# Attention and soft mixture of experts on one core: the order of queries, norms, gk, Gram products and of attention's end

## The chip, the cores and the metric

The kernel runs on one core of one Trainium2 chip. The metric is the device time of one execution in microseconds (us). Engines are named PE (TensorE; PEld is its weight load), DVE (VectorE), ACT (ScalarE), POOL (GpSimd) and SP (SyncE).

## The reference

Eight batches of 512 tokens with 256 features go through two blocks. The first is an attention whose rows of scores are divided by their own length, not put through a softmax; the second a soft mixture of 8 experts with 128 slots each.

```python
dots = einsum('bhid,bhjd->bhij', q, k)            # 16 heads of 16
norm = sqrt(sum(dots * dots, axis=-1, keepdims=True))
attn = dots / maximum(norm, EPS) * norm_g + norm_b
out  = einsum('bhij,bhjd->bhid', attn, v)         # then w_out, b_out
...
logits   = einsum('bnd,esd->bnes', xn, sn)        # rmsnorm of tokens and slots
dispatch = softmax(logits, axis=1)                # over tokens
combine  = softmax(logits.reshape(b, n, e * s), axis=-1)
slots = einsum('bnd,bnes->besd', xn, dispatch)
eo    = gelu(slots @ w1 + b1) @ w2 + b2           # per expert
out   = einsum('bmd,bnm->bnd', eo, combine)
...
x = x + layernorm(attention(layernorm(x)))
x = x + layernorm(moe(layernorm(x)))
```

## The kernel before

Each engine has its instruction stream written out by hand, with semaphores between them; an engine works through its stream in order, so the order of the calls is the schedule.

Since the scores are not put through a softmax, attention is computed without them: from the Gram matrix G = xn^T xn of a batch (256 x 256), gk = G Wk^T, head products gk^T with Wk and Wv (two matrices per head, cut out by a mask), and then these times q. The squared norm of a row of scores is q^T (K^T K) q. Products are made in three passes of rounded operands: each operand is split into a high part (ACT rounds it, `round_...`) and a low part (DVE or POOL subtracts the high part, `rest_of_...`), and PE multiplies high with high, high with low and low with high (`PASSES`). For batches from 3 on the Gram matrix is symmetric by construction (`symmetric(b)`): PE multiplies half of the high part (`xn_half`, made by POOL in `halve_xn`) and the low part with the high part, and the transpose is added afterwards.

The attention of one batch overlaps three batches: `attention(b)` is the front of batch b (Gram, queries, gk, heads), the back of batch b - 1 (heads times q, norms, scaling, projection) and the end of batch b - 2 (layernorm of the projection, residual). On PE one such step of some 16 us runs in this order, with the line at which its matmuls stand in the profile: Gram of x (L864), heads times q (L951), transposes of Gram (L873), queries of half 0 (L936, six matmuls in two parts) around the norms (L965) and the transpose of the norms (L975), the first three matmuls of the queries of half 1 (L936), value sums in odd batches (L913), gram_times_k (L886), spread_norms of both halves (L981), the last three matmuls of the queries (L936), head_products (L897), projection (L990).

What PE's steps wait for around the change:
- `head_products` waits for gk_split: DVE's `rest_of_gk` (L2179) behind ACT's `round_gk` (L1444).
- `spread_norms` transposes the inverse norms, which ACT spread out as roots (`root_norm`, L1465). DVE's `scale_o` (L2209) multiplies with them, ACT's `round_oT` (L1477) makes the high part and adds the value sums, DVE's `rest_of_oT` (L2214) the low part; `projection` waits for the latter per half.
- `gram_of_x` of the next batch waits for xn_split (DVE's `rest_of_xn`, L2131) and, if symmetric, for xn_halved (POOL's `halve_xn`, L718); both follow ACT's `round_xn` (L1385), which waits for the last piece of DVE's `norm_x` (L2110).
- `heads_times_q` waits for heads_ready (`keep_heads`, L2161 and L2164) and for proj_ready (`keep_proj`, L2226), and keep_proj for ACT's squares of x2 (L1509).

DVE's order in the same step, from the norms on: clamp_norm (L2194), invert_norm (L2203), pieces of add_proj (L2239) and norm_x (L2110), keep_sums, scale_o 0, rest_of_gk, scale_o 1, the last quarter of norm_x, rest_of_oT 0 and 1, rest_of_xn, keep_heads, then keep_proj of the next step. In batch 7 (`before_y`) there is no next x, and `make_y(0)` (L2362) stands between rest_of_gk and scale_o 1.

After batch 7's front, `last_back_and_first_weights` does its back together with the MoE weights of batch 0: logits (L1068) of the 8 experts, kept and scaled by DVE (`keep_logits`, L2391), exponentials on ACT (L1648), the inverse of the sum (`invert_sum`, L2420) on DVE, the division on POOL (L755), transposes on PE (`transpose_dispatch`, L1078), high part on ACT (`round_dispatch`, L1660), low part on DVE (`rest_of_dispatch`, L2425), and `fill_slots` (L1094). y is the normed x2 (`make_y`, L2362), its high part `round_y` (L1641) on ACT and its low part `rest_of_y` (L762) on POOL. In `weights_of(1, second=True)` DVE's `shift_of_tokens` (L2431, L2437) makes the row minimum of batch 0, which PE spreads in `spread_shift` (L1114).

Of the kernel before, what the change touches and what calls it, by code (L numbers as in the profile page):

```python
# [13 lines left out]
def attention_then_soft_moe(nc, x, x_t, slots_t, wqkv_t, wout_t, bout, norm_g, norm_b, gamma, slot_gamma,  # L14
# [7 lines left out]
    NT = N // P  # L22
    KD = D // P
# [33 lines left out]
    with ExitStack() as ctx:  # L57
# [173 lines left out]
        x2_loaded = sem("x2_loaded")  # L231
# [483 lines left out]
        def _(pool):  # L715
# [53 lines left out]
                    .then_inc(w2_centred, 1)  # L769

            def weights_of(b, centre=False):
                y_at = (3, 4) if is_batch(b, 0) else (4, 6)
                for m in range(E):
                    if m in y_at:
                        rest_of_y(b, y_at.index(m))
                    normalise_dispatch(b, m)
                    if centre and (b, m) in OUT_ROW_AT:
                        centre_out_rows(OUT_ROW_AT.index((b, m)))
# [57 lines left out]
        def _(pe):  # L836
# [3 lines left out]
            def gram_of_x(b, first):  # L840

                if first:
                    pe.wait_ge(half_split, 1)
                else:
                    pe.wait_ge(qT_ready, b * KD)
                    if is_batch(b, 1):
                        pe.wait_ge(half_split, 2)
                        pe.wait_ge(gram_split, 1)
                    else:
                        pe.wait_ge(xn_split, b + 1)  # L850
                    if is_batch(b, 2):
                        pe.wait_ge(heads_ready, b)
                if symmetric(b):
                    pe.wait_ge(xn_halved, b - THIRD + 1)
                    steps = [(t, i, rhs) for t in range(NT) for i, rhs in ((0, xn_half[:, t, :]), (1, xn_r[:, 0, t, :]))]
                else:
                    steps = [(t, i, xn_r[:, j, t, 0:D if j else DZ]) for t in range(NT) for i, j in PASSES]
                for m in (1, 0) if symmetric(b) else (0, 1):
                    if symmetric(b) and m == 0:
                        pe.wait_ge(heads_ready, b)  # L860
                    for n, (t, i, rhs) in enumerate(steps):
                        if (first or is_batch(b, 1)) and m == 0 and n == len(steps) // 2:
                            pe.wait_ge(xn_split, b + 1)
                        last = pe.matmul(gram_bank(b, m)[:, 0:rhs.shape[-1]], xn_r[:, i, t, m * P:(m + 1) * P],  # L864
                                         rhs, start=(n == 0), stop=(n == len(steps) - 1), skip_group_check=True)
                last.then_inc(gram_in_psum, 1)
# [129 lines left out]
            def attention(b, odd, it=0, back=True, first_back=False, second_back=False, before_y=False):  # L996


                gram_of_x(b, not back)
                if back:  # L1000
                    heads_times_q(b - 1, first_back)
                if symmetric(b):
                    transpose_gram(b)
                if back:
                    queries(b, odd, it, 0, end=3)
                    norms(b - 1, None if odd and not is_batch(b, 1) else sums_through(b - 1, True, it))
                    queries(b, odd, it, 0, 3)
                    transpose_norms(b - 1, first_back)
                    queries(b, odd, it, 1, end=3)
                    if odd:  # L1010
                        value_sums(b)
                else:
                    queries(b, odd, it, 0)
                gram_times_k(b)
                if back:
                    for h in range(KD):
                        spread_norms(b - 1, h)
                    queries(b, odd, it, 1, 3)
                else:
                    queries(b, odd, it, 1)  # L1020
                    value_sums(b)
                head_products(b)
                if before_y:
                    transpose_y(0, 0, first=True, to=0)
                if back:
                    projection(b - 1)
# [313 lines left out]
        def _(sc):  # L1340
# [346 lines left out]
            def last_back_and_first_weights():  # L1687

                b = B - 1
                square_proj(b - 1)  # L1690
                root_proj(b - 1)
                for h in range(KD):
                    keep_o(b, h, False)
                keep_norms(b)
                square_x2(b - 1, 0, 2)
                for h in range(KD):
                    root_norm(b, h)
                square_x2(b - 1, 2, NT)
                root_x2(B // 2, B - 1)
                for h in range(KD):  # L1700
                    round_oT(b, False, True, 0, h)
                for m in range(RING):
                    exp_dispatch(0, m, True)
                for k in range(KD):
                    round_y(0, k, True)
                round_dispatch(0, 0, True)
                exp_dispatch(0, 4, True)
                round_dispatch(0, 1, True)
                round_dispatch(0, 2, True)
                exp_dispatch(0, 5, True)  # L1710
                round_dispatch(0, 3, True)
                exp_dispatch(0, 6, True)
                round_dispatch(0, 4, True)
                round_yT(1, first=True)
                exp_dispatch(0, 7, True)
                round_dispatch(0, E - 3, True)
# [282 lines left out]
        def _(dve):  # L1999
# [248 lines left out]
            def attention(b, odd, it=0, front=True, following=True, back=True, end=True, first_back=False,  # L2248
# [50 lines left out]
                    add_proj(b - 2, 3, NT)  # L2299
                if following and symmetric(b):  # L2300
                    norm_x(b + 1, NT // 2, NT - 1)
                if back:
                    scale_o(b - 1, 0)
                if following and not back:
                    invert_x_std(b + 1)
                    norm_x(b + 1, 0, NT // 2)
                if front:
                    rest_of_gk(b)
                if before_y:
                    make_y(0, False)  # L2310
# [1 line left out]
                    norm_x(b + 1, NT // 2, NT)  # L2312
                if back:
                    scale_o(b - 1, 1)
                if following and symmetric(b):
                    norm_x(b + 1, NT - 1, NT)
                if back:
                    for h in range(KD):
                        rest_of_oT(b - 1, not odd, h)
                if front and not back:  # L2320
                    rest_of_second()
                    dve.wait_ge(consts_loaded, 16 * N_CONSTS)
# [29 lines left out]
                dve.wait_ge(y_step, 4 * n + 4)  # L2352
                v.tensor_tensor(sc_y[:, cols], length, inv_dev, ALU.mult).then_inc(y_scaled, 1)

            def make_y(b, free=True):
                dve.wait_ge(x2_loaded, 16 * (b + 1))
                dve.wait_ge(y_scaled, 1)
                if free:
                    dve.wait_ge(y_split, (b - 1) * KD)
                for t in range(NT):  # L2360
                    at = b * NT + t
                    last = v.tensor_scalar(y_of(b)[:, t, :], x2[:, t, :], mv_x[:, ds(at, 1), 0:1].rearrange(  # L2362
                        "p a c -> p (a c)"), sc_y[:, ds(at, 1)], ALU.subtract, ALU.mult)
                last.then_inc(y_ready, 1)

            def rest_of_yT(b, k, at=6):
                dve.wait_ge(yT_hi, b * KD + k + 1)
# [72 lines left out]
            def last_back_and_first_weights():  # L2440
# [14 lines left out]
                keep_logits(0, 3, True)  # L2455
                for h in range(KD):
                    rest_of_oT(b, True, h)
                invert_sum(0, 0)
                make_y(1, False)
                invert_sum(0, 1)  # L2460
                keep_logits(0, 4, True)
                invert_sum(0, 2)
                keep_logits(0, 5, True)
                invert_sum(0, 3)
                keep_proj(b, False)
                rest_of_dispatch(0, 0)
# [19 lines left out]
            def weights_of(b, second=False, last=False):  # L2486
# [5 lines left out]
                for m in range(E):  # L2492
                    keep_logits(b, m, False, second)
                    if second and m == 0:
                        rest_of_dispatch(b - 1, E - 2)
                    if m:
                        invert_sum(b, m - 1)
                    if second and m == 1:
                        shift_of_tokens(b - 1, second)
                    if m == 1:  # L2500
                        rest_of_dispatch(b - 1, E - 1)
                    if m == E - 1 and not last:
                        for k in range(KD):
                            rest_of_yT(b + 1, k)
                    for n in SECOND_SHIFT[m] if second else [m + 1] if m + 1 < E else []:
                        shift_combine(b - 1, n, second)
                    if second and m == 3:
                        scale_y(1, B // 2, B - 1)
                    if is_batch(b, 3) and m % 2:
                        add_proj(B - 1, m // 2, m // 2 + 1)  # L2510
                    if is_batch(b, 5) and m == 4:
                        scale_y(2, B - 1, B)
                    if m:
                        fold_min(b, m, False)
                    if m >= 2:
                        rest_of_dispatch(b, m - 2)
                    if m == 5 and not last:
                        make_y(b + 1)
# [365 lines left out]
```

## Time and profile before

| | us |
|---|---|
| median of 3 executions | 809.77 |
| lowest, highest | 808.77, 810.43 |
| the profiled execution | 808.82 |
| its span | 807.0 |

Over the span PE is busy 98% (PEld 86%), DVE 86%, ACT 80%, POOL 24%. The clock granted to PE is 0.999 of full speed. Attention takes the first 150 us or so, the MoE weights until about 375 us, the experts until about 700 us, the combination the rest. The chain that ended last is PE for 75% of the span and DVE for 4%. A busy PE is not PE at its peak: matmuls overlap, and their ends are modelled, so the distance of starts is what the timeline tells safely. In the timeline several like instructions stand in one row (xN), whose start is that of the first.

### The profile page before, as it was taken

Reading aid. Unit: us, or ns where it says so; the run is one execution under the profiler, and the core shown is the slowest. Engines: PE = TensorE matmul, PEld = TensorE weight load, DVE = VectorE, ACT = ScalarE, POOL = GpSimd, SP = SyncE. Lnnn points to the kernel's source line nnn. Section 1 sums busy time; section 2 is a strip of 40 time slices with the busy share of each in tenths; the row PEclk is TensorE's granted clock in tenths of the full one; section 3 lists DMA queues with packets and bytes.
Section 4 is the critical chain, followed back from the end, with each engine's and each line's share of the span. In section 5 each row is a group of like instructions: output and inputs, shape, how many; then the busy total and the mean of one; then the engine's idle time right before and its main releaser. Section 6 shows DMA issues by size and latency. Waiting matters only on the chain.

```text
span 807.0 us, 16641 instructions
## 1 busy us (share of the span) xinstructions
PE 793.0 (98%) x5162; PEld 691.5 (86%) x5162; DVE 691.4 (86%) x1343; ACT 641.7 (80%) x1296; POOL 194.5 (24%) x238
## 2 busy tenths in 40 slices
PE   8999999999999999999999999999999999999997
PEld 8767776777878888878989999999999999999997
DVE  8889998899999999898768888888888888488776
ACT  5888887856887887788578988888898988777775
POOL 0322230313322344353211404041414131000000
PEclk9999999999999999999999999999999999999999
DMA  9322411112223343225003030202102020376893
GB/s 301 136 79 80 142 66 54 53 52 93 79 105 122 135 148 105 78 80 209 1 1 105 1 105 1 104 0 63 41 28 76 1 103 0 113 252 206 272 299 111
DMA packets 55012, 80.70 MB, mean 100 GB/s; under 512 B 3248, under 2 KB 33840, under 8 KB 54832
## 3 DMA queue, kind: packets, MB, share of 16 engines
q1 hardware_dynamic: 54960, 80.07, 29.6%
q8 instruction: 25, 0.41, 0.2%
q14 instruction: 27, 0.22, 0.1%
HBM read 54.89 MB, written 25.17 MB: 99 GB/s over the span
## 4 chain that ended last, share of the span: by engine, by line
PE 75%; DVE 4%; ACT 1%; issue 1%; POOL 0%; DVEq 0%; ACTq 0%; POOLq 0%
PE bank L1209 23%; PE bank L1253 17%; PE bank L1318 11%; PE bank L1094 9%; PE bank L1068 8%; PE bank L1201 3%; PE bank L1078 3%; DVE run_min L2405 1%; PE bank L1058 1%; DVE disp_r L2425 1%; DVE comb L2414 1%; DVE neg_lt L2391 1%; PE bank L1114 0%; PE bank L1104 0%; ACT squared L1991 0%
## 5 line engine op out<-in xcount | busy, mean ns | idle before, releaser
L1209 PEld LDWEIGHTS bank<-w_r,act_r 128*128 128x128 f32 x1536 | 199.2, 190 | 11.3 <-issue 1.0
L1209 PE MATMUL bank<-w_r,act_r 128*128 128x256 f32 x1536 | 202.7, 282 | 0.0
L1094 PE MATMUL bank<-disp_r,y_r 128*128 128x512 f32 x384 | 103.4, 406 | 0.6 <-DVE disp_r L2425 0.4
L1068 PE MATMUL bank<-yT_r,snT 128*128 128x512 f32 x384 | 100.2, 396 | 0.6 <-DVE slots_eo L2391 0.6
L2641 DVE TENSOR_TENSOR act_r<-act,act_r 128x512 fp32r<-128x512 f32 x112 | 83.6, 753 | 18.5 <-ACT act_r L1819 18.3
L1318 PE MATMUL bank<-eo_r,comb_r 128*128 128x258 f32 x768 | 92.1, 282 | 0.0
L1318 PEld LDWEIGHTS bank<-eo_r,comb_r 128*128 128x128 f32 x768 | 92.0, 189 | 0.0
L1253 PE MATMUL bank<-snT,w_op 128*128 128x512 f32 x336 | 87.7, 395 | 0.2 <-DVE act L2635 0.2
L1068 PEld LDWEIGHTS bank<-yT_r,snT 128*128 128x128 f32 x384 | 71.4, 188 | 18.2 <-DVE slots_eo L2391 1.3
L1094 PEld LDWEIGHTS bank<-disp_r,y_r 128*128 128x128 f32 x384 | 67.7, 188 | 13.3 <-DVE disp_r L2425 1.0
L1819 ACT ACTIVATE act_r<-act 128x512 fp32r<-128x512 f32 x112 | 70.9, 633 | 10.1
L1648 ACT ACTIVATE disp<-neg_lt,neg_max 128x512 f32<-128x512 f32 x56 | 40.5, 723 | 38.1 <-DVE neg_lt L2391 38.0
L755 POOL TENSOR_SCALAR disp<-disp,rz_disp 128x512 f32<-128x512 f32 x56 | 40.1, 716 | 124.7 <-DVE rz_disp L2420 124.7
L1253 PEld LDWEIGHTS bank<-snT,w_op 128*128 128x128 f32 x336 | 59.5, 189 | 10.3 <-DVE act L2635 0.6
L1253 PE MATMUL bank<-w_first,w_op 128*128 128x512 f32 x252 | 67.5, 394 | 0.0
L807 POOL TENSOR_TENSOR w_sum<-stage 128x128 f32<-128x128 f32 x28 | 14.6, 522 | 205.6 <-DMA stage<-in_w 118.9
L2635 DVE TENSOR_TENSOR act<-bank,act 128x512 f32<-128x512 f32 x56 | 38.6, 689 | 14.4 <-PE bank L1253 12.7
L1253 PEld LDWEIGHTS bank<-w_first,w_op 128*128 128x128 f32 x252 | 43.7, 190 | 6.2 <-DVE act L2635 0.2
L2425 DVE TENSOR_TENSOR disp_r<-bank,disp_r 128x512 fp32r<-128x512 f32 x64 | 43.5, 682 | 5.1 <-ACT disp_r L1660 4.7
L1812 ACT ACTIVATE act<-act,b_sb 128x512 f32<-128x512 f32 x56 | 40.1, 716 | 9.6 <-DVE act L2635 8.0
L1675 ACT ACTIVATE comb<-comb,zero_col 128x512 f32<-128x512 f32 x64 | 45.3, 714 | 2.2 <-DVE comb L2414 2.1
L2391 DVE TENSOR_SCALAR_CACHE_REDUCE neg_lt<-bank,se_scale 128x512 f32<-128x512 f32 x56 | 41.6, 742 | 3.8 <-DVE comb L2414 2.7
(237 smaller groups left out, 1622.6 us busy)
## 6 DMA issues: line engine op xcount, KB each, us to landing
combine_scratch<-comb SPq DMA_DIRECT2D x64, 256.0 KB, 2.0
stage<-in_w SPq DMA_DIRECT2D x16, 1024.0 KB, 5.3
stage<-combine_scratch SPq DMA_DIRECT2D x4, 2048.0 KB, 9.0
snT<-combine_scratch SPq DMA_DIRECT2D x4, 2048.0 KB, 9.4
slots_eo<-in_x_t SPq DMA_DIRECT2D x8, 512.0 KB, 5.6
x_scratch<-stage SPq DMA_DIRECT2D x8, 512.0 KB, 3.3
x<-x_scratch SPq DMA_DIRECT2D x8, 512.0 KB, 4.5
x_d<-x_scratch SPq DMA_DIRECT2D x8, 512.0 KB, 9.7
```

The costliest lines, as they stand in the source:

```text
L755: nc.gpsimd.tensor_scalar(dispatch(b, m), dispatch(b, m), dispatch_cols(b, m)[2], 1.0, ALU.mult, ALU.mult).then_inc(disp_normed, 1)
L1068: last = pe.matmul(bank[m % 2][:, :], snT[:, i, k, m * S:(m + 1) * S], yT_r[:, j, k, :], start=(n == 0), stop=(n == len(steps) - 1))
L1094: last = pe.matmul(bank[4 + k][:, :], y_r[:, i, t, k * P:(k + 1) * P], disp_r[h][:, j, t, :], start=(n == 0), stop=(n == len(fill_steps) - 1))
L1209: done = pe.matmul(bank[BH + 2 * f + c // 2][:, (c % 2) * D:(c % 2 + 1) * D], act_r[:, tile, a, c * S:(c + 1) * S], w2_r[:, w, j, :], star ...
L1253: done = pe.matmul(target[:, :], w1_op[:, g % 2, a, LEFT_AT[n], :], slot_operand(n)[:, c, :], start=(n in (0, 3) and s == 0), stop=(s == 2 ...
L1318: done = pe.matmul(bank[4 * u + t][:, 0:DZ], comb_r[:, m % RING, i, t * P:(t + 1) * P], eo_r[u][:, j, m, :], start=(m == 0 and n == 0), st ...
L1648: act_fn(dispatch(b, m), neg_logits(b, m), ACT.Exp, bias=least, scale=-1.0, accum_out=total).then_inc(disp_exp, 1)
L1675: act_fn(comb[:, m % RING, :], comb[:, m % RING, :], ACT.Exp, bias=zero_col[:], scale=-1.0)\
L1819: act_fn(act_r[:, tile, 0, :], kept_tile(g, tile), ACT.Copy).then_inc(h_hi, 1)
L2391: v.tensor_scalar(neg_logits(b, m), bank[m % 2][:, :], se_scale[:, m:m + 1], None, ALU.mult, ALU.min, accum_out=dispatch_cols(b, m)[0]).th ...
L2425: v.tensor_tensor(disp_r[h][:, 1, :, cols], bank[2 + m % 2][:, :].rearrange("p (t s) -> p t s", t=NT), disp_r[h][:, 0, :, cols].bitcast(F3 ...
L2641: v.tensor_tensor(act_r[:, tile, 1, :], kept_tile(g, tile), act_r[:, tile, 0, :].bitcast(F32), ALU.subtract).then_inc(h_split, 1)
```

## The change

Five places change; no instruction is added but a wait, and none is taken away:

1. PE, attention: `queries(b, odd, it, 1, 3)` goes ahead of the two `spread_norms`.
2. DVE, attention: `rest_of_gk` goes ahead of `scale_o` 0 (it stood behind it), and `rest_of_oT` 0 ahead of the last quarter of `norm_x`.
3. PE, Gram matrix of symmetric batches: for each half the four products of the low part come first, then the four with xn_half; the wait for xn_halved stands ahead of the fifth matmul.
4. First weights: DVE takes keep_logits 4 and the first half of `make_y(1)` ahead of invert_sum 0, and keep_logits 5 ahead of invert_sum 2; ACT rounds dispatch 0 ahead of y, and the second half of y behind the exponential of 4; POOL's rest_of_y of batch 0 stands ahead of experts 4 and 5 in place of 3 and 4.
5. Second weights, DVE: shift_of_tokens goes ahead of keep_logits 1 in place of behind invert_sum 0.

```diff
-                y_at = (3, 4) if is_batch(b, 0) else (4, 6)
+                y_at = (4, 5) if is_batch(b, 0) else (4, 6)
...
-                    pe.wait_ge(xn_halved, b - THIRD + 1)
-                    steps = [(t, i, rhs) for t in range(NT) for i, rhs in ((0, xn_half[:, t, :]), (1, xn_r[:, 0, t, :]))]
+                    steps = [(t, 1, xn_r[:, 0, t, :]) for t in range(NT)] + [(t, 0, xn_half[:, t, :]) for t in range(NT)]
...
+                        if symmetric(b) and m == 1 and n == NT:
+                            pe.wait_ge(xn_halved, b - THIRD + 1)
...
                 gram_times_k(b)
                 if back:
+                    queries(b, odd, it, 1, 3)
                     for h in range(KD):
                         spread_norms(b - 1, h)
-                    queries(b, odd, it, 1, 3)
...
-                for k in range(KD):
-                    round_y(0, k, True)
                 round_dispatch(0, 0, True)
+                round_y(0, 0, True)
                 exp_dispatch(0, 4, True)
+                round_y(0, 1, True)
                 round_dispatch(0, 1, True)
...
+                if front and back:
+                    rest_of_gk(b)
                 if back:
                     scale_o(b - 1, 0)
...
-                if front:
+                if front and not back:
                     rest_of_gk(b)
...
                 if back:
                     scale_o(b - 1, 1)
+                if back:
+                    rest_of_oT(b - 1, not odd, 0)
                 if following and symmetric(b):
                     norm_x(b + 1, NT - 1, NT)
                 if back:
-                    for h in range(KD):
-                        rest_of_oT(b - 1, not odd, h)
+                    rest_of_oT(b - 1, not odd, 1)
...
-            def make_y(b, free=True):
+            def make_y(b, free=True, begin=0, end=NT):
...
+                keep_logits(0, 4, True)
+                make_y(1, False, 0, NT // 2)
                 invert_sum(0, 0)
-                make_y(1, False)
+                make_y(1, False, NT // 2, NT)
                 invert_sum(0, 1)
-                keep_logits(0, 4, True)
+                keep_logits(0, 5, True)
                 invert_sum(0, 2)
-                keep_logits(0, 5, True)
                 invert_sum(0, 3)
...
                     if second and m == 0:
                         rest_of_dispatch(b - 1, E - 2)
+                        shift_of_tokens(b - 1, second)
                     if m:
                         invert_sum(b, m - 1)
-                    if second and m == 1:
-                        shift_of_tokens(b - 1, second)
```

## Rows read from the trace of the kernel before

**Rows 1.** Stretches of 20 us: PE, PEld, DVE, ACT, POOL busy (count), clock, DMA, GB/s

```profile
80.00:100.00 20.00, 19.18 (x150) 15.37 (x149) 18.05 (x43) 16.14 (x40) 4.84 (x4) 1.00 0.41 129
...
160.00:180.00 20.00, 18.86 (x96) 15.26 (x97) 19.22 (x45) 11.84 (x25) 4.18 (x5) 1.00 0.08 28
```

**Rows 2.** List of waits: us in total, times, longest

```profile
PE bank L897 <- DVE gk_r L2179: 2.9, 7, 0.6
```

**Rows 3.** Timeline, all engines, batch 5: start, us, line, tiles, [idle before]

```profile
94.06 1.68 PE L886 MATMUL bank<-wqkv_r,gram_r 128*128 128x256 f32 x12
...
95.58 1.03 PE L981 MATMUL bank<-ident,qGq 128*128 128x128 f32 x8
...
95.83 0.60 ACT L1444 ACTIVATE gk_r<-bank 128x512 fp32r<-128x512 f32 x1 [0.73 <-PE bank L886]
96.31 0.69 DVE L2209 TENSOR_TENSOR o_n<-bank,o_n 128x512 f32<-128x512 f32 x1 [0.50 <-PE bank L981]
...
96.37 0.94 PE L936 MATMUL bank<-xT_r,wqkv_r 128*128 128x512 f32 x3
...
96.92 0.68 DVE L2179 TENSOR_TENSOR gk_r<-bank,gk_r 128x512 fp32r<-128x512 f32 x1
...
97.09 0.72 ACT L1477 ACTIVATE oT_r<-o_n,vb 128x512 fp32r<-128x512 f32 x1 [0.17 <-issue]
...
97.66 1.70 PE L897 MATMUL bank<-wqkv_r,gk_r 128*128 128x256 f32 x12 [0.35 <-DVE gk_r L2179]
98.11 0.40 DVE L2110 TENSOR_SCALAR xn<-slots_eo,mv,rstd 128x256 f32 x1
...
98.44 1.44 DVE L2214 SCALAR_TENSOR_TENSOR oT_r<-o_n,vb,oT_r 128x512 fp32r<-128x512 f32 x2
98.92 1.04 ACT L1385 ACTIVATE xn_r<-xn 128x1024 fp32r<-128x1024 f32 x1
...
99.23 3.14 PE L990 MATMUL bank<-wout_r,oT_r 128*128 128x256 f32 x24
```

**Rows 4.** Timeline of PE, batch 6: heads times q, gram_times_k, projection

```profile
104.37 1.95 PE L951 MATMUL bank<-qT,heads 64*64 64x512 f32 x16
...
109.76 1.70 PE L886 MATMUL bank<-wqkv_r,gram_r 128*128 128x256 f32 x12
...
115.21 3.12 PE L990 MATMUL bank<-wout_r,oT_r 128*128 128x256 f32 x24
```

**Rows 5.** Timeline of DVE and of ACT, batch 6

```profile
102.61 1.29 DVE L2226 TENSOR_TENSOR stage<-bank,stage 128x512 f32<-128x512 f32 x2 [0.54 <-ACT squares L1509]
...
112.21 0.68 DVE L2209 TENSOR_TENSOR o_n<-bank,o_n 128x512 f32<-128x512 f32 x1
...
111.56 0.60 ACT L1444 ACTIVATE gk_r<-bank 128x512 fp32r<-128x512 f32 x1
...
114.81 1.05 ACT L1385 ACTIVATE xn_r<-xn 128x1024 fp32r<-128x1024 f32 x1
```

**Rows 6.** Timeline of PE: norms of batch 7

```profile
124.08 0.64 PE L965 MATMUL bank<-qGq,head_sel 128*32 128x128 f32 x16 [0.58 <-DVE qGq L2186]
```

**Rows 7.** Timeline of DVE, then of PE, first and second weights

```profile
150.68 0.16 DVE L2420 RECIPROCAL rz_disp<-z_disp 128x1 f32<-128x1 f32 x1 [1.26 <-ACT slots_eo L1648]
...
168.99 0.74 DVE L2391 TENSOR_SCALAR_CACHE_REDUCE neg_lt<-bank,se_scale 128x512 f32<-128x512 f32 x1
...
169.73 0.67 DVE L2431 TENSOR_REDUCE tok_min<-bank 128x4 f32<-128x512 f32 x1
...
153.31 1.66 PE L1068 MATMUL bank<-yT_r,snT 128*128 128x512 f32 x6 [0.49 <-DVE slots_eo L2391]
...
155.99 0.63 PE L1078 MATMUL bank<-ident,slots_eo 128*128 128x128 f32 x4 [0.58 <-DVE disp_r L2425]
...
171.39 0.50 PE L1114 MATMUL bank<-diag,ones_r 128*128 128x512 f32 x1 [1.14 <-DVE diag L2437]
...
186.99 1.66 PE L1094 MATMUL bank<-disp_r,y_r 128*128 128x512 f32 x6 [0.40 <-DVE disp_r L2425]
```

More of the change, by code:

```diff
@@ L2353, in scale_y @@
                 v.tensor_tensor(sc_y[:, cols], length, inv_dev, ALU.mult).then_inc(y_scaled, 1)
-            def make_y(b, free=True):
[L2356 to L2360, printed above, removed]
+            def make_y(b, free=True, begin=0, end=NT):
+                if begin == 0:
+                    dve.wait_ge(x2_loaded, 16 * (b + 1))
+                    dve.wait_ge(y_scaled, 1)
+                    if free:
+                        dve.wait_ge(y_split, (b - 1) * KD)
+                for t in range(begin, end):
                     at = b * NT + t
@@ L2363, in make_y @@
                         "p a c -> p (a c)"), sc_y[:, ds(at, 1)], ALU.subtract, ALU.mult)
-                last.then_inc(y_ready, 1)
+                if end == NT:
+                    last.then_inc(y_ready, 1)
             def rest_of_yT(b, k, at=6):
```

## The prediction

> **What bounds the kernel now.** I read the table of stretches first. In attention (the first 160 us) the columns to compare are PE, DVE and ACT: of 20 us, matmul is busy 19.18, DVE 18.05, ACT 16.14 [rows 1]. PE is the bound by its busy time, but DVE is close behind it, so an order that makes DVE idle at a bad place can take over. In the stage of the first MoE weights (160 to 180 us) DVE is the fuller one, 19.22 against 18.86 [rows 1]. Then the list of waits: PE waited 7 times for the low part of gk, 2.9 us in all [rows 2]. That is the wait that the change aims at, once per batch from 1 to 7. Then the timeline of one batch's end, which shows what is late next. All times below are those of the profiled execution (span 807.0 us, 808.82 us in all), which is 0.95 us under the median of 809.77.
>
> **Attention, the part that is aimed at.** In batch 5 gram_times_k starts at 94.06. The spread of the norms follows at 95.58, the last three query steps at 96.37, head_products at 97.66 after a wait for DVE, and the projection at 99.23 [rows 3]. The new order on PE is query steps, spread, heads.
> - *Heads.* ACT's high part of gk is done at 95.83 + 0.60 = 96.43. DVE now takes the low part at once, 96.50 to 97.18, so that heads can start at 97.24 in place of 97.66: 0.42 us earlier. PE itself has the queries (96.37 to heads' slot at 97.14: 0.77 for three steps) and the spread (95.58 to 96.37: 0.79) behind it at 97.14, so only 0.1 of the wait stays. Seven times 0.4 to 0.6 would be about 3.4 us.
> - *What is late next: the projection.* It needs spread, scale_o, round_oT and rest_of_oT of head group 0, one after the other on PE, DVE, ACT, DVE. From the start of the spread to scale_o are 96.31 - 95.58 = 0.73; scale_o takes 0.69; ACT takes over 0.09 later (97.09 against 97.00) and needs 0.72; then, by the nearest row, about 0.13 until DVE's rest_of_oT (the same as from the fourth transpose to scale_o), 0.74 for it, and 0.05 to PE [rows 3]. That is 3.15 from the spread's start. The spread now starts 1.52 + 0.77 after gram_times_k, so the projection can't start sooner than 2.29 + 3.15 = 5.44 after gram_times_k. Before it started 5.17 after it in batch 5 (and much the same in 1 and 3), and 5.45 in batch 6 (and 2 and 4) [rows 3, 4]. So the wait doesn't go; it moves from heads to the projection, and costs 0.3 us in batches 1, 3 and 5 and nothing of its own in 2, 4 and 6. The old slack of that chain was 0.5 (in batch 5 rest_of_oT could have followed round_oT at 97.94 but started at 98.44, behind other work of DVE), and the move takes 0.77.
> - *The last quarter of norm_x.* On DVE it stood between scale_o 1 and rest_of_oT 0, in a hole; now it stands behind rest_of_oT 0, which waits for ACT. Counted from the moment F at which DVE is free for scale_o 0 (112.21 in batch 6), ACT began round_xn at 114.81, F + 2.60 [rows 5]. Now it is rest_of_gk 0.60, scale_o 0.69, 0.08, round_oT 0.72, 0.11, rest_of_oT 0.69 to the next start, norm_x 0.40, 0.06: F + 3.35. So round_xn comes 0.75 later in each of batches 3 to 6. In batch 3, as in the like batch 5, where scale_o was set by PE's spread, the spread's delay is added in part: 99.83 against 98.92, 0.91.
> - *Does that lateness matter?* It does if ACT and DVE have no slack behind it. ACT goes from round_xn through the copies and squares without a hole to the squares that free proj; DVE waits 0.54 for these before keep_proj at 102.61 [rows 5]; the gram's copies and low parts and the norms' reciprocals and roots follow in a row, up to gk's high part at 111.56, which begins 0.10 before the roots' end [rows 5]. On PE the same lateness comes back through proj_ready (keep_proj ends at 102.61 + 1.29 = 103.90, heads times q starts at 104.37 [rows 4, 5]: slack 0.4) and gram_split (a like slack). In batch 4 PE, 0.28 late by itself, can start gram_times_k 0.57 late, but gk's high part is 0.92 late; the projection follows it, 0.9 late. From then on the ring ACT-DVE-PE sets the period and each batch adds 0.75. In batch 7 PE already waited 0.58 for DVE's qGq [rows 6], so there PE takes over the whole lateness.
> - *Batch 7's end* has no norm_x. The make_y between the scalings hides most of the reorder; scale_o 1 comes about 0.15 later, behind gk and y.
> - *Gram's low products first.* They need no xn_half, which POOL makes 2.08 us long behind round_xn; the wait moves 4 matmuls (0.48 us) later. Before, POOL was just in time. With round_xn later, this hides 0.48 of a lateness of about 0.6; PE waits 0.1 to 0.25 and then again for proj_ready, so it neither adds to the sum nor takes from it. Without this edit 0.3 us per batch would come on top.
>
> Sum for attention: batch 1, 0.3; batch 3, 0.91; batches 4 to 6, 3 x 0.75 = 2.25; batch 7, 0.15. That is +3.6 us. Batch 1's 0.3 stays, since everything of batch 2 stands behind it. Bounds of the latencies that I took from neighbours (0.05 to 0.2 for ACT to DVE) move it by 0.3.
>
> The Trainium skill, "VectorE: DVE Perf Modes", section "The DRAIN you can't avoid", says that the next DVE op does not start until the pipe is empty. The trace speaks against it here: rest_of_gk starts 0.61 after a scale_o of 0.69 [rows 3]. By the page the 0.60 steps above would be 0.68, and the sum some 0.3 us more; I go by the rows.
>
> **The first weights.** After the last rest_of_oT (from 149.42) DVE waited 1.26 us for ACT's first exponential, which invert_sum 0 at 150.68 needs, and make_y and keep_logits 4 stood behind that [rows 7]. Now keep_logits 4 and half of make_y fill this hole, keep_logits 5 follows at 151.6 and keep_proj at 152.9, 1.1 earlier. PE's wait of 0.49 for logits 6 goes. The transposes of dispatch 2 waited 0.58 for DVE's first low part, until 155.99 [rows 7]; now that ends at 154.75, PE gets there at 154.6, and they start at 154.8, 1.1 earlier. ACT rounds dispatch 0 ahead of y, 0.8 earlier; half of y then stands before dispatch 1 and takes most of that back. POOL's rest_of_y moves one place later and has its y in time; normalise 3 goes ahead of it, so nothing there is later. Followed step by step fill_slots starts 1.1 earlier, and DVE's fold_min row is 1.0 to 1.2 earlier. At least 0.6 and at most 1.3 (the hole of 1.26) is won.
>
> **The second weights.** The shift's row minimum and diagonal move ahead of keep_logits 1. They started at 169.73, PE waited 1.14 us for them, until 171.39 [rows 7]. Their input was there before keep_logits 1 began at 168.99, so they start 0.74 earlier. But keep_logits 1, inverse, low part and shift now come behind, and DVE has the same work to do until keep_logits 2, which began 0.2 after DVE was free for it. So DVE wins 0.2 to 0.3 of the 0.73, and DVE sets PE's next wait, 0.40 at 186.99 [rows 7]. Between 0 and 0.74; I take 0.3.
>
> Together the two ends give -1.1 - 0.3 = -1.4 us (between -0.6 and -2.0). All of it lies in a stretch where PE waits; after 187 us PE has hardly a wait until the end, so nothing is added or hidden there.
>
> **Sum.** +3.6 - 1.4 = +2.2 us: 811.0 on the profiled execution's scale, 812.0 against the median.
>
> **Rivals.**
> 1. *The lateness of round_xn is absorbed* (it starts later, but the holes of ACT and DVE take it). Then attention costs only the projection's own delay, 3 x 0.3 + 0.15 = 1.0 us, and the kernel ends at 809.77 + 1.0 - 1.4 = 809.4, not slower. For it: ACT is busy 16.14 of 20 only. Against it: its holes are waits for DVE in the same ring. It decides at a slack of about 0.7 per batch. Chance 0.22.
> 2. *The wait for gk goes and nothing takes its place*, as if rest_of_oT came in time: -3.4 - 1.4, 805.0. The chain of 3.15 us in [rows 3] speaks against it; it would need 0.8 less. Chance 0.12, with other mixtures on that side 0.04.
> 3. *The two ends give nothing*, since ACT and DVE behind them are as full as before: 813.4. Against it the hole of 1.26. Chance 0.12.
> 4. The forecast, 811.0 to 813.2: chance 0.50.
>
> **How the numbers follow.** Within 0.2% is 808.2 to 811.4, about what a measurement of this kernel can tell from no change. Slower: most of the forecast (0.44) and rival 3 (0.12), 0.56. Same: most of rival 1 (0.17) and the forecast's lower edge (0.06), 0.23. Faster: rival 2 with mixtures (0.16) and the rest of rival 1 (0.05), 0.21. The range reaches from 807.3, between rivals 1 and 2, to 813.8, over rival 3.
>
> **What the profile after would show.** Heads start about 3.2 us after gram_times_k (3.60 before in batch 5) with a wait of 0.1 or 0.3; the projection waits 0.6 to 0.8 us for oT_r and starts 5.4 or more after gram_times_k; round_xn on ACT starts 0.3 to 0.4 after the projection, where it was 0.3 to 0.4 before it; the period from projection to projection is 16.7 in the batch without value sums (15.98 before). fill_slots starts about 1.1 us earlier counted from the last projection. If the projection has no wait, the chain is wrong; if round_xn is late and the period stays, rival 1 holds.

## The result and the profile after

| | before, us | after, us |
|---|---|---|
| median (15 executions each) | 809.43 | 811.25 |
| lowest, highest | 808.68, 810.43 | 810.74, 815.2 |
| span of the profiled execution | 807.0 | 808.9 |

The ratio of the times is 1.0025, with a 95% interval from 1.0018 to 1.0032: the kernel is slower by 0.25%. The interval excludes no change, but reaches a little under the 0.2% that the prediction took for the least to be told from none. In microseconds it is 1.8 by the medians and 1.9 by the spans.

The stretches of 20 us (busy us of PE, PEld, DVE, ACT, POOL) answer to [rows 1]:

```profile
80.00:100.00 20.00, 19.12 (x149) 15.29 (x148) 17.32 (x42) 15.27 (x39) 4.79 (x4) 1.00 0.34 105
...
160.00:180.00 20.00, 19.48 (x105) 15.85 (x104) 19.13 (x44) 11.69 (x27) 5.42 (x7) 1.00 0.13 45
```

In attention DVE and ACT are busy 0.7 and 0.9 us less of the same 20, with one op less in it (42 for 43, 39 for 40). The stretch shows work that came a little earlier in the kernel before, so this is a hint that they wait more and not a measure of it. In the weights PE is busier, 19.48 against 18.86.

The waits of PE, in the list of waits of the changed kernel (us in total, times, longest), answer to [rows 2]:

```profile
PE bank L991 <- DVE oT_r L2215: 4.3, 7, 0.8
...
PE bank L966 <- DVE qGq L2187: 0.9, 1, 0.9
...
PE bank L1115 <- DVE diag L2443: 0.7, 2, 0.4
...
PE bank L1095 <- DVE disp_r L2431: 0.5, 1, 0.5
...
PE bank L1079 <- DVE disp_r L2431: 0.3, 1, 0.3
```

The wait of head_products for gk is gone from the list, and the projection (now L991) waits seven times for the low part of o in its place, 4.3 us against the 2.9 of before. The end of batch 5, in the timeline of all engines, answers to [rows 3] (lines behind the diff are one or more higher):

```profile
95.71 1.68 PE L887 MATMUL bank<-wqkv_r,gram_r 128*128 128x256 f32 x12
...
97.23 0.87 PE L937 MATMUL bank<-xT_r,wqkv_r 128*128 128x512 f32 x3
...
97.49 0.60 ACT L1445 ACTIVATE gk_r<-bank 128x512 fp32r<-128x512 f32 x1 [0.73 <-PE bank L887]
...
97.94 1.03 PE L982 MATMUL bank<-ident,qGq 128*128 128x128 f32 x8
...
98.12 0.69 DVE L2180 TENSOR_TENSOR gk_r<-bank,gk_r 128x512 fp32r<-128x512 f32 x1 [0.66 <-ACT gk_r L1445]
...
98.73 1.28 DVE L2210 TENSOR_TENSOR o_n<-bank,o_n 128x512 f32<-128x512 f32 x2
...
98.87 1.70 PE L898 MATMUL bank<-wqkv_r,gk_r 128*128 128x256 f32 x12
99.50 1.34 ACT L1478 ACTIVATE oT_r<-o_n,vb 128x512 fp32r<-128x512 f32 x2 [0.92 <-issue]
100.32 0.75 DVE L2215 SCALAR_TENSOR_TENSOR oT_r<-o_n,vb,oT_r 128x512 fp32r<-128x512 f32 x1 [0.31 <-ACT oT_r L1478]
...
100.99 0.41 DVE L2111 TENSOR_SCALAR xn<-slots_eo,mv,rstd 128x256 f32 x1
...
101.13 3.13 PE L991 MATMUL bank<-wout_r,oT_r 128*128 128x256 f32 x24 [0.56 <-DVE oT_r L2215]
...
101.43 1.06 ACT L1386 ACTIVATE xn_r<-xn 128x1024 fp32r<-128x1024 f32 x1 [0.60 <-DVE xn L2111]
```

Counted from gram_times_k (95.71), heads start at 3.16 (3.60 before) without a wait, and the projection at 5.42 (5.17 before) after a wait of 0.56 for DVE. DVE was idle 0.31 ahead of rest_of_oT 0, where the last quarter of norm_x had been; that piece now starts at 100.99, and ACT's round_xn at 101.43, 0.30 behind the projection's start, where it had been 0.31 ahead of it.

The same places in batch 6, in the timelines of ACT and of DVE, answer to [rows 5]:

```profile
101.43 1.06 ACT L1386 ACTIVATE xn_r<-xn 128x1024 fp32r<-128x1024 f32 x1 [0.60 <-DVE xn L2111]
...
112.66 1.33 ACT L1466 ACTIVATE qGq<-nrm,zero_col 128x512 f32<-128x512 f32 x2 [0.30 <-DVE nrm L2204]
113.90 0.58 ACT L1445 ACTIVATE gk_r<-bank 128x512 fp32r<-128x512 f32 x1
...
116.00 1.34 ACT L1478 ACTIVATE oT_r<-o_n,vb 128x512 fp32r<-128x512 f32 x2 [1.03 <-DVE o_n L2210]
117.94 1.06 ACT L1386 ACTIVATE xn_r<-xn 128x1024 fp32r<-128x1024 f32 x1 [0.60 <-DVE xn L2111]
```

```profile
105.14 1.29 DVE L2227 TENSOR_TENSOR stage<-bank,stage 128x512 f32<-128x512 f32 x2 [0.54 <-ACT squares L1510]
...
112.01 0.56 DVE L2204 RECIPROCAL nrm<-nrm 128x64 f32<-128x64 f32 x1
...
114.55 0.68 DVE L2180 TENSOR_TENSOR gk_r<-bank,gk_r 128x512 fp32r<-128x512 f32 x1
115.15 1.27 DVE L2210 TENSOR_TENSOR o_n<-bank,o_n 128x512 f32<-128x512 f32 x2
116.83 0.75 DVE L2215 SCALAR_TENSOR_TENSOR oT_r<-o_n,vb,oT_r 128x512 fp32r<-128x512 f32 x1 [0.40 <-ACT oT_r L1478]
117.49 0.41 DVE L2111 TENSOR_SCALAR xn<-slots_eo,mv,rstd 128x256 f32 x1
```

From DVE's moment F (114.55) to round_xn (117.94) it is 3.39, against 2.60 before. From round_xn to the next round_xn it is 16.51, against 15.89.

PE's waits behind that, in its timeline, answer to [rows 6] and [rows 7]:

```profile
117.72 3.11 PE L991 MATMUL bank<-wout_r,oT_r 128*128 128x256 f32 x24 [0.76 <-DVE oT_r L2215]
...
127.22 0.64 PE L966 MATMUL bank<-qGq,head_sel 128*32 128x128 f32 x16 [0.93 <-DVE qGq L2187]
...
135.37 1.09 PE L1059 MATMUL bank<-ident,y 128*128 128x128 f32 x8 [0.21 <-DVE y L2367]
136.72 3.11 PE L991 MATMUL bank<-wout_r,oT_r 128*128 128x256 f32 x24 [0.26 <-DVE oT_r L2215]
...
158.26 0.63 PE L1079 MATMUL bank<-ident,slots_eo 128*128 128x128 f32 x4 [0.29 <-DVE disp_r L2431]
...
172.91 0.51 PE L1115 MATMUL bank<-diag,ones_r 128*128 128x512 f32 x1 [0.41 <-DVE diag L2443]
```

Batch 7's norms wait 0.93 for DVE (0.58 before); logits 6 of the first weights wait no more, the dispatch transposes 0.29 (0.58), and the spread of the shift 0.41 (1.14).

Distances of starts in the profiled executions, all from the starts in PE's timeline, say where the time went. They repeat from kernel to kernel within about 0.05 us where nothing is changed (0.1 us over all of attention), much better than whole times do, and so I use them below. "Projection of batch b" is the one that PE makes in step b, at the end of that batch's front:

| us | before | after | difference |
|---|---|---|---|
| gram_times_k to projection, batch 1 | 5.12 | 5.50 | +0.38 |
| projection of batch 1 to that of batch 7 | 100.13 | 103.22 | +3.09 |
| that to the first fill_slots | 26.46 | 25.42 | -1.04 |
| that to the first spread_shift | 11.52 | 10.77 | -0.75 |
| that to the third spread_shift | 52.79 | 53.12 | +0.33 |
| that to the experts' first product | 144.21 | 144.28 | +0.07 |

Attention loses 3.5 us and the two weight stages win 1.5 back: 2.0 in all.

### The profile page after: what moved, and what is told of

The parts are those of the page before. It is cut to its first block, busy times and chain, and to the rows that moved or that the text cites. A ratio compares the mean times of both kernels' runs of the same rounds, so it can differ in the third digit from the quotient of the medians.

```text
span 808.9 us, 16639 instructions
## 1 busy us (share of the span) xinstructions
PE 793.3 (98%) x5162; PEld 691.4 (85%) x5162; DVE 691.2 (85%) x1343; ACT 641.2 (79%) x1296; POOL 194.5 (24%) x238
## 4 chain that ended last, share of the span: by engine, by line
PE 74%; DVE 4%; ACT 2%; issue 1%; POOL 0%; DVEq 0%; ACTq 0%; POOLq 0%
PE bank L1210 23%; PE bank L1254 17%; PE bank L1319 11%; PE bank L1095 9%; PE bank L1069 8%; PE bank L1202 3%; PE bank L1079 3%; DVE run_min L2411 1%; DVE comb L2420 1%; PE bank L1059 1%; DVE disp_r L2431 1%; DVE neg_lt L2397 1%; PE bank L1115 0%; PE bank L1105 0%; ACT slots_eo L1649 0%
```

## The experiments

Theory: attention loses because the wait for gk only moves to the projection, and because round_xn comes later in a ring of ACT, DVE and PE that has almost no slack; the weights win by themselves. The main rival is that lateness of round_xn is absorbed, so that only the delay of the spread costs. All kernels were timed in five rounds beside the kernel before, and all compute the full result.

### The two halves of the change

`ends_only` is the kernel before with parts 4 and 5, `attn_only` with parts 1 to 3.

```diff
 # ends_only, against the changed kernel: parts 4 and 5 stay, and in attention
-                    queries(b, odd, it, 1, 3)
                     for h in range(KD):
                         spread_norms(b - 1, h)
+                    queries(b, odd, it, 1, 3)
 ...
 # (rest_of_gk, norm_x and the Gram products too as before)
```

> The kernel before with parts 4 and 5 alone (first and second weights). Theory: they win 1.4 us, so 808.0 us against 809.4, with fill_slots of the first batch 1.1 us and the first spread_shift 1.9 us earlier, and about 0.4 of that given back by the third spread_shift. Rival (the two ends win only because attention left ACT and DVE late): under 0.5 us, 809.0 or more.

> The kernel before with parts 1 to 3 alone (attention). Theory: 3.3 to 3.6 us longer, 812.7 to 813.0; the last projection of the front batches (batch 7) starts 3.3 us later. If the two groups of edits don't add, the sum of this and the ends differs from the changed kernel's +1.9 by over 0.5 us.

Measured: ends_only 807.79 us, ratio 0.9983 (0.9966 to 0.9999); attn_only 812.48 us, ratio 1.0033 (1.0021 to 1.0046), beside 809.32 for the kernel before. That is -1.5 and +3.2, together +1.6 (before rounding) against +1.8 for the whole. In attn_only the distance from batch 1's projection to batch 7's is 103.20, in ends_only 100.11. The two halves add by these distances, and neither needs the other; the interval of ends_only only just excludes no change.

### Is it round_xn's lateness or the spread's delay?

`norm_back` undoes one line of the changed kernel, `norm_only` does that one line alone.

```diff
 # norm_back, against the changed kernel (norm_only: the reverse, against the kernel before)
-                if back:
-                    rest_of_oT(b - 1, not odd, 0)
                 if following and symmetric(b):
                     norm_x(b + 1, NT - 1, NT)
                 if back:
-                    rest_of_oT(b - 1, not odd, 1)
+                    for h in range(KD):
+                        rest_of_oT(b - 1, not odd, h)
```

> The changed kernel, with the last quarter of norm_x back ahead of rest_of_oT 0 on DVE (all else changed). Theory (round_xn's lateness makes 2.3 of the 3.3 us): round_xn starts ahead of the projection again, the period from projection to projection falls back to 16.6 and 16.0, and the kernel takes 809.0 us. Rival (the delay of spread_norms makes the loss by itself): it stays at 811.

> The kernel before with one edit: the last quarter of norm_x behind rest_of_oT 0. No chain of the projection is longer, round_xn is 0.35 us later in each of batches 3 to 6 (DVE does one op of 0.69 ahead of it and skips a hole of 0.3). Theory: the ring ACT-DVE-PE has almost no slack, so 0.7 to 1.3 us longer, about 810.4. Rival (lateness is absorbed): the projection can start up to 0.15 earlier, 809.0 to 809.4.

Measured: norm_back 809.22 us, ratio 0.9997 (0.9982 to 1.0012); norm_only 810.25 us, ratio 1.0012 (0.9996 to 1.0027). The time of norm_only alone is not clear of no change. The distances tell more. Its profiled execution lost some 5 us ahead of batch 1's projection: PE waited 2.04 us for DVE at the norms there, and the granted clock was 0.82 of full from 26 to 30 us and 0.50 (1.2 GHz) from 30 to 34 us. From 40 us on it was 1.00 again. From projection 1 on it goes

| from projection to projection, us | 1-2 | 2-3 | 3-4 | 4-5 | 5-6 | 6-7 | sum | round_xn after the projection, batches 3 to 6 |
|---|---|---|---|---|---|---|---|---|
| before | 16.43 | 17.08 | 15.99 | 16.45 | 15.98 | 18.20 | 100.13 | -0.31, -0.40, -0.31, -0.40 |
| after | 16.81 | 17.11 | 16.60 | 17.11 | 16.59 | 19.00 | 103.22 | 0.30, 0.21, 0.30, 0.22 |
| norm_back | 16.81 | 17.12 | 16.01 | 16.69 | 16.02 | 18.30 | 100.95 | -0.39, -0.48, -0.39, -0.49 |
| norm_only | 16.43 | 17.06 | 16.18 | 16.87 | 16.21 | 18.64 | 101.39 | 0.02, 0.04, 0.02, 0.02 |
| gram_undone | 16.80 | 17.12 | 16.79 | 17.31 | 16.77 | 19.01 | 103.80 | 0.30, 0.21, 0.31, 0.21 |
| pe_undone | 16.81 | 17.12 | 16.60 | 17.10 | 16.60 | 19.01 | 103.24 | 0.30, 0.21, 0.30, 0.21 |
| gk_undone | 16.85 | 17.82 | 16.40 | 17.16 | 16.38 | 18.92 | 103.53 | -0.32, -0.41, -0.32, -0.41 |
| sums_late | 16.44 | 16.64 | 15.91 | 15.97 | 15.92 | 17.69 | 98.57 | -0.39, -0.41, -0.38, -0.41 |

Moving the quarter of norm_x back takes 2.27 of the 3.09 us away: the theory's 2.3. Doing only that move costs 1.26, though the projection then comes sooner after gram_times_k (5.13 in batch 5 against 5.17). So lateness of round_xn is not absorbed. In norm_only it reaches PE by way of POOL: the list of waits of PE has a row for xn_half that the kernel before hasn't, since the Gram products still wait for xn_half ahead of the first matmul. The changed kernel has no such row, so that for its own loss norm_back is the evidence, and norm_only shows the same for the old order of the Gram products:

```profile
PE bank L897 <- DVE gk_r L2179: 2.8, 7, 0.6
...
PE bank L864 <- POOL xn_half L718: 1.4, 4, 0.4
```

What is left in norm_back, 0.82 from batch 1 to 7 and 0.38 in batch 1, is the price of a later scale_o (with Gram's new order in it): its projection waits as often and as long as in the changed kernel. Whether scale_o is later because of the spread's new place on PE or because of gk's low part ahead of it on DVE, the next two runs tell. Of the 0.82, 0.38 falls on batch 2, where the prediction had put nothing.

```profile
PE bank L991 <- DVE oT_r L2215: 4.3, 7, 0.8
```

### Which engine's order moves heads and projection?

`gk_undone` has PE's new order with DVE's old one; `pe_undone` has DVE's new order with PE's old one. Both keep the other parts of the change.

```diff
 # gk_undone, against the changed kernel
-                if front and back:
-                    rest_of_gk(b)
                 if back:
                     scale_o(b - 1, 0)
 ...
-                if front and not back:
+                if front:
                     rest_of_gk(b)
 # (and norm_x and rest_of_oT as in norm_back)
```

> The changed kernel with DVE's attention order of before (part 2 undone): PE takes the last query steps ahead of the spread, but DVE takes scale_o 0 ahead of gk's low part. Theory (heads hang on DVE's order): scale_o 0 comes 0.77 later with the spread and gk's low part behind it, so heads start about 4.3 us after gram_times_k in the odd batches (3.2 in the changed kernel) and the projection 0.3 later than in norm_back; about 811.6 us. Rival (PE's order is what brings heads forward): heads at 3.2, 809.2 or less.

```diff
 # pe_undone, against the changed kernel
-                    queries(b, odd, it, 1, 3)
                     for h in range(KD):
                         spread_norms(b - 1, h)
+                    queries(b, odd, it, 1, 3)
```

> The changed kernel with the spread ahead of the last query steps on PE again (part 1 undone). Theory: DVE waits for gk's high part ahead of scale_o 0 anyway, which then starts at the same time; so the same as the changed kernel within 0.5 us, 811.2, with round_xn as late behind the projection. Rival (PE's order is the loss): projection 5.2 after gram_times_k in the odd batches, 809.5 or less.

Measured: gk_undone 811.99 us, ratio 1.0029 (1.0017 to 1.0041); pe_undone 811.58 us, ratio 1.0021 (1.0005 to 1.0036). In pe_undone every distance of the table is that of the changed kernel within 0.01 (their sum within 0.02), and heads start 3.15 and the projection 5.41 after gram_times_k in batch 5, as in the changed kernel (3.16 and 5.42): with gk's low part first on DVE, PE's order is without effect. Its batch 5, in the timeline of all engines:

```profile
96.00 1.67 PE L887 MATMUL bank<-wqkv_r,gram_r 128*128 128x256 f32 x12
...
97.51 1.03 PE L982 MATMUL bank<-ident,qGq 128*128 128x128 f32 x8
...
98.40 0.69 DVE L2180 TENSOR_TENSOR gk_r<-bank,gk_r 128x512 fp32r<-128x512 f32 x1 [0.64 <-ACT gk_r L1445]
...
99.01 1.28 DVE L2210 TENSOR_TENSOR o_n<-bank,o_n 128x512 f32<-128x512 f32 x2
...
101.41 0.38 PE L991 MATMUL bank<-wout_r,oT_r 128*128 128x256 f32 x1 [0.57 <-DVE oT_r L2215]
```

The spread is back at 1.51 after gram_times_k, and still scale_o starts at 3.01, as in the changed kernel (3.02): it follows gk's low part (2.40) on DVE, and not the spread. In gk_undone heads start 4.31 after gram_times_k, the projection 5.89, and PE waits for gk 7.3 us:

```profile
PE bank L898 <- DVE gk_r L2180: 7.3, 7, 1.0
```

So PE's edit, which was to bring the queries ahead of a wait, is harmful without DVE's edit (3.40 more than before from batch 1 to 7) and inert beside it. DVE's edit by itself gains heads 0.44 and loses the projection 0.25 in batch 5.

### Gram's low products first

`gram_undone` has the alternating products and the wait ahead of the first matmul again, with all else changed.

```diff
 # gram_undone, against the changed kernel
-                    steps = [(t, 1, xn_r[:, 0, t, :]) for t in range(NT)] + [(t, 0, xn_half[:, t, :]) for t in range(NT)]
+                    pe.wait_ge(xn_halved, b - THIRD + 1)
+                    steps = [(t, i, rhs) for t in range(NT) for i, rhs in ((0, xn_half[:, t, :]), (1, xn_r[:, 0, t, :]))]
 ...
-                        if symmetric(b) and m == 1 and n == NT:
-                            pe.wait_ge(xn_halved, b - THIRD + 1)
```

> The changed kernel with the Gram products alternating and the wait for xn_halved ahead of the first (part 3 undone). Theory of the prediction: PE then waits 0.4 to 0.5 us more for POOL in each of the Gram products of batches 4 to 7, of which 0.2 to 0.3 reaches the end: 0.5 to 1.2 us longer than the changed kernel, 811.7 to 812.4. Rival (proj_ready and DVE set the pace anyway): the same, 811.2.

Measured: 812.03 us, ratio 1.0031 (1.0019 to 1.0043); 0.4 to 0.8 us over the changed kernel, which the times alone don't tell from nothing. By the distances it is 0.58, about 0.19 in each of three batches and nothing in the last, where PE waits for DVE's qGq. From the list of waits and from ACT's timeline of this run:

```profile
PE bank L864 <- POOL xn_half L718: 1.9, 4, 0.5
...
102.64 1.06 ACT L1385 ACTIVATE xn_r<-xn 128x1024 fp32r<-128x1024 f32 x1 [0.60 <-DVE xn L2110]
...
114.03 1.34 ACT L1465 ACTIVATE qGq<-nrm,zero_col 128x512 f32<-128x512 f32 x2
```

and from ACT's timeline of the kernel before:

```profile
110.32 1.34 ACT L1465 ACTIVATE qGq<-nrm,zero_col 128x512 f32<-128x512 f32 x2
```

From round_xn to the start of the roots it is 11.39 here (102.64 to 114.03), as in the kernel before (98.92 to 110.32: 11.40) and in norm_only (11.42), but 11.23 in the changed kernel (101.43 to 112.66). The old Gram order thus hands on the whole lateness of round_xn: the period in batch 6 is 0.79 over that of before, and the lateness from F on is 0.79 too. The new order takes some 0.2 of it away (0.18 to 0.20 in the periods). No run has the new Gram order without the other edits of attention; since the kernel before shows no wait of PE for xn_half, a gain there would have to come from elsewhere, but that is argued and not measured.

### The two weight stages apart

`first_only` is the kernel before with part 4, `second_only` with part 5.

```diff
 # second_only, against the kernel before
                         rest_of_dispatch(b - 1, E - 2)
+                        shift_of_tokens(b - 1, second)
                     if m:
                         invert_sum(b, m - 1)
-                    if second and m == 1:
-                        shift_of_tokens(b - 1, second)
```

> The kernel before with part 4 alone (first weights). Theory: fill_slots starts 25.4 us after batch 7's projection in place of 26.5, the stage from there to the first spread_shift stays at 11.5, and 1.0 us reaches the end: 808.4 us against 809.4. Rival (DVE behind it takes it back): 809.4.

> The kernel before with part 5 alone (second weights). Theory: the first spread_shift comes 0.75 us earlier, 10.8 after fill_slots, the next two stages take 0.33 more since DVE's work is the same, and 0.4 is left: 809.0 us. Rival (all of it is left): 808.7; or nothing: 809.4.

Measured: first_only 808.15 us, ratio 0.9988 (0.9979 to 0.9998); second_only 808.80 us, ratio 0.9997 (0.9988 to 1.0007), beside 809.10 for the kernel before. The second alone can't be told from no change by its time, and the interval of the first only just excludes it. The distances tell: in first_only fill_slots comes 25.40 after batch 7's projection (26.46 before) and all stages behind are those of before within 0.03; in second_only the first spread_shift comes 0.75 earlier and the way to the third takes 53.12 in place of 52.79, so that 0.42 is left.

### A version that beats both

The runs say that in the odd batches PE's own work and then the two chains from gram_times_k set the pace, and that delaying either chain loses. `sums_late` starts one of them sooner instead: the eight value-sum matmuls, which nothing near needs, go from ahead of gram_times_k into PE's wait for gk.

```diff
 # sums_late, against ends_only
 # PE
                     queries(b, odd, it, 1, end=3)
-                    if odd:
-                        value_sums(b)
 ...
                     for h in range(KD):
                         spread_norms(b - 1, h)
+                    if odd:
+                        value_sums(b)
                     queries(b, odd, it, 1, 3)
 # DVE
                 if end:
                     add_proj(b - 2, 2, 3)
-                if odd:
-                    keep_sums(b, it)
 ...
                 if front:
                     rest_of_gk(b)
+                if odd:
+                    keep_sums(b, it)
```

> The kernel ends_only with one more edit: in the odd batches the eight value-sum matmuls (0.9 us) go from ahead of gram_times_k to behind the spread of the norms on PE, and keep_sums on DVE behind gk's low part. They fill PE's wait for gk and start the gk chain 0.9 earlier. Theory (in the odd batches PE's own work and then the chain from gk sets the pace): heads without a wait, 0.4 to 0.5 us less in each of batches 1, 3, 5 and 7, 1.5 to 2 us together, about 806. Rival (the ring of ACT and DVE takes 16.5 us in odd batches too): the same as ends_only, 807.8.

Measured: 805.47 us, ratio to the kernel before 0.9951 (0.9937 to 0.9965), and 0.7% under the changed kernel, which was timed in other rounds. PE waits for gk three times only:

```profile
PE bank L965 <- DVE qGq L2186: 2.0, 2, 1.4
PE bank L897 <- DVE gk_r L2179: 1.6, 3, 0.6
```

From batch 1's projection to batch 7's it is 98.57, 1.54 less than in ends_only (100.11). The gain is at the distances that end in an odd batch (2-3, 4-5 and 6-7: 0.45, 0.49 and 0.53 less), as the theory has it. Batch 1's own share has to be counted from inside the batch, since the start of the kernel differs by over 1 us from one profiled execution to the next. From the first queries of half 1 to the projection, in PE's timeline of the kernel before and then of sums_late:

```profile
26.54 0.94 PE L936 MATMUL bank<-xT_r,wqkv_r 128*128 128x512 f32 x3
...
33.28 3.03 PE L990 MATMUL bank<-wout_r,oT_r 128*128 128x256 f32 x24
...
28.15 0.94 PE L936 MATMUL bank<-xT_r,wqkv_r 128*128 128x512 f32 x3
...
34.40 3.04 PE L990 MATMUL bank<-wout_r,oT_r 128*128 128x256 f32 x24
```

That is 6.74 before and 6.25 in sums_late, so batch 1 gives 0.49 as well. From projection 3 to projection 6 all distances are now 15.91 to 15.97: the value sums no longer lengthen the odd batches. From round_xn to round_xn it is 15.89 in batch 6 (98.98 to 114.87), so that the ring of ACT, DVE and PE probably sets the pace now; no run tests that.

## Why the prediction was right

The forecast was 812.0 us, with attention at +3.6 and the weights at -1.4. It came out at 811.25. Of the 0.75 between them 0.34 is that the kernel before has a median of 809.43 by 15 executions, where 3 had given 809.77; the change itself cost +1.8 where +2.2 was forecast. The mechanism held in the main: the wait moved on to the projection, round_xn came late, and that lateness was not absorbed. But three steps of attention missed (which chain sets scale_o, the even batches, Gram's products), and their errors have opposite signs, so that attention's 3.5 is nearer to 3.6 than its steps are.

- *Heads.* Forecast 3.2 after gram_times_k with a wait of 0.1 to 0.3; measured 3.16 in batch 5 and 3.31 in batch 6, with no wait in the list. Right; the small wait didn't come.
- *The projection is late next.* Forecast at 5.44 or more after gram_times_k, with a wait of 0.6 to 0.8; in batch 5 measured 5.42 with 0.56. That it is late next is right. The reason given, the spread's new place on PE, is not what sets it: in pe_undone the spread is back in its old place and the projection still starts at 5.41. What sets scale_o is gk's low part ahead of it on DVE, which happens to give the same start as the forecast's chain (3.02 after gram_times_k by both). The agreement of the number is luck in this part. The delay of the projection is 0.38 in batch 1 and 0.23 to 0.25 in batches 3 and 5, for 0.3 forecast.
- *Batches 2, 4 and 6.* The forecast put nothing of its own there. Measured, the projection comes 0.30 later after gram_times_k in each of them: in batch 6 at 5.75 with a wait of 0.76, where it had been 5.45. Gk's high part begins 1.93 after gram_times_k (1.80 before), and from F to the projection it takes 3.17 us where the forecast's own terms make about 3.0.
- *round_xn.* Forecast F + 3.35 in place of F + 2.60; measured F + 3.39. Right.
- *The ring has no slack, and Gram's products.* The forecast was 0.75 per batch with the new order of the Gram products, which should neither add nor take, and 0.3 more without it. Measured in batch 6 it is 0.61 with it and 0.79 without (gram_undone). So the ring has no slack that shows, as forecast, but the size of the term is that of the old Gram order; the new one takes about 0.19 per batch off, and none in batch 7. That the lateness isn't absorbed is shown by norm_back, and for the old Gram order by norm_only.
- *The sum of attention.* From batch 1 on the forecast was 0.3 for batch 1, nothing for 2, 0.91 up to batch 4 and 2.40 for the rest; the distances grew by 0.38, 0.38, 0.64 and 2.07. That is 3.47 against 3.61: 0.46 too little at the start, 0.60 too much behind it.
- *First weights.* Forecast -1.1, measured -1.04. *Second weights.* Forecast -0.74 at the shift and -0.3 in the end; measured -0.75 and -0.42. Right.
- *The range* of 807.3 to 813.8 was wide for rivals 1 and 2. Rival 1 (absorbed) fell with norm_back and norm_only, rival 2 (nothing takes the place of the wait) with the projection's 4.3 us of waits, and rival 3 (the weights give nothing) with ends_only.
- *The spacing on DVE.* The Trainium skill, "VectorE: DVE Perf Modes", section "The DRAIN you can't avoid", says in the same paragraph as what the prediction took from it that an op which is not held starts earlier. The trace agrees with this: rest_of_gk starts at 98.12 with a length of 0.69, and scale_o follows at 98.73, 0.61 later. Without this half of the paragraph the forecast for attention would have been some +3.9, further from the measured 3.5.

## What to carry to other kernels

A wait at the head of one product says only which input is last there; before it is taken away by reordering, write out the chain of every other product that is fed from the same engines, from a common start, and compare the two sums: here one chain won 0.44 us and the other lost 0.25 to 0.30, and a third piece of work, which had sat in a hole, was moved out of it for 2.3 us of the 3.5 that attention lost. A piece that fills an engine's hole must not be moved behind the wait that makes the hole. Where PE waits for a chain, look for PE work ahead of that chain's start that nobody needs soon, and move it into the wait.

## What I had not expected of the hardware

Distances of starts inside one profiled execution repeat within about 0.05 us per batch between executions of different kernels, and within 0.1 us over the 100 us of attention (100.11 to 100.19 in the four kernels whose attention is that of before). Medians of whole times move by 0.65 us for the same kernel (809.10 to 809.75). So effects of 0.2 us per batch can be read from single profiles, which the times can't tell. The exception was the start of the kernel, up to batch 1's projection: it differed by over 1 us, and by 5 us in norm_only, where the granted clock fell to 0.50.
